# The ninth weight unit's split on GpSimd moved behind three roots, and the halves of rounds spread over a recurrence's steps

## The chip, the cores and the metric

One Trainium2 chip, eight cores, one launch of one program on all of them. The metric is the device time in microseconds of the slowest core, median of the runs.

## What is computed

Two decoder layers on x (2 x 512 tokens x 128), each with self-attention, cross-attention to 77 context tokens and a mixture of 8 experts (2 chosen) plus a shared one, every step followed by a layer normalisation. What matters here is the second layer: its self-attention is a delta-rule recurrence, its cross-attention has l2-normalised queries and keys, and its expert network is gated (nine units of gate, up and down weights).

```python
def step(S, inp):                       # L1 attention, per token, 4 heads, 32 x 64 state
    qt, kt, vt, bt = inp
    pred = jnp.einsum('bhk,bhkv->bhv', kt, S)
    vd = bt[..., None] * (vt - pred)
    S = S + kt[..., None] * vd[..., None, :]
    return (S, jnp.einsum('bhk,bhkv->bhv', qt, S))
...
o = o * rsqrt(mean(o * o) + 1e-05) * o_norm_w          # per head
x = _layernorm(x + (x + o.reshape(...) @ Wo))
x = _layernorm(x + L1_xattn(x, ctx))                   # Q = l2norm(x @ Wq + bq), a norm of its own
x = _layernorm(x + L1_ffn(x))                          # shared + 2 of 8 experts, silu(x gw) * (x uw) @ dw
```

## The kernel before

Each core owns 128 tokens. It computes all 512 tokens of its batch through layer 0 (four tiles of 128, `HT`), since the recurrence needs every earlier token, and from the recurrence's end on only its own tile (`OT`, the last). Bass is used directly: every engine has its own program in written order, and counting semaphores tie them together. So the order inside one engine's program is the schedule.

**The recurrence in chunks.** 512 tokens are 16 chunks of 32 (`NC`), four to a tile (`CT`). For each tile three rounds of small multiplications solve the chunk's triangular system: `first(t)`, `taken(t)`, `solved(t)`. Each has 16 multiplications of 64x64 by 96 columns, or in halves (`LOW`, `HIGH`: two heads each) 8. ScalarE (VectorE for tile 0) copies each round's result out of PSUM before the next round can read it. From the solved tile, `d_new(n)` and `transition(n)` make chunk n's new part of the state and its 32x32 transition; ScalarE copies the transition (`d_m`). The state then walks through the chunks: `d_step(n)` on TensorE multiplies state and transition, and VectorE adds (L1309) and hands the state to the next step. In the slot behind each step TensorE does `d_new(n + 2)`, `transition(n + 2)` and whatever `rest_of_slot(n)` holds: a half round, a whole one, the transposition of d_wo, or `keep_warm`. Steps 12 to 15 also apply the states to the own tile (`d_against_state`). `keep_warm(n, bank, w)` is n multiplications of zeros, w columns wide, whose result nobody reads; the list `W` holds their counts.

**The weight units.** The second expert network takes its fp32 weights as two fp16 halves. For unit e ScalarE casts the high half (`high_f`, L540); for units 0 to 3 VectorE makes the low half beside layer 0's experts; for units 4 to 8 ScalarE scales the staged weights (`scale_f`, L547) and GpSimd subtracts (L506). SP loads the nine units into five staging slots. Units 7 and 8 are cast and scaled by ScalarE at the end of the recurrence and behind it; unit 8's scaling follows the load of the exponential's table.

**The roots.** GpSimd's power instruction (L433, `root`) makes each inverse root: four columns for the recurrence's heads, then one column each for the normalisation of the recurrence's result, the query's l2 norm, the cross-attention's inner normalisation, its outer one, and the last. VectorE prepares the operand (L1326 for the first, L876 for the others) and waits for the root. With the first root it adds the four heads' output products (L1330), and the normalised tile is turned by TensorE (L1398), multiplied by the query weights (L1874), squared and summed by ScalarE, scaled by VectorE (L1338), and turned again (L1877) for the attention scores (L1881). Fillers stand ahead of L1398 (twelve) and ahead of L1877 (eight).

Of the kernel before, what the change touches and what calls it, by code (L numbers as in the profile page):

```python
# [25 lines left out]
OT = HT - 1  # L26
# [10 lines left out]
NE = E + 1  # L37
# [8 lines left out]
CT = P // CH  # L46
# [11 lines left out]
KB = GH * GK + GH  # L58


W = (28, 2, 4, 14, 8, 22, 4, 1, 19, 3, 3, 12, 8, 3, 17, 3, 0, 5, 6, 0, 3, 2, 4, 4, 3)


XS, WS, HS = 2.0 ** 10, 2.0 ** 6, 2.0 ** 4
# [29 lines left out]
def program(nc, a):  # L94
    ctx = ExitStack()
    with ctx:
# [114 lines left out]
        d_uw = cut(HT, GH, GV + GK)  # L211
# [43 lines left out]
        def s(name):  # L255
            if name not in sems:
                sems[name] = sem(name)
            return sems[name]
# [89 lines left out]
        BY_DVE_F = len(F_BESIDE_C)  # L348
# [34 lines left out]
        V_ONE, Y_ONE = rt[:, 0, 32:33], rt[:, 0, 36:37]  # L383
# [36 lines left out]
        def _(pool):  # L420
# [8 lines left out]
            def root(n, v, y, rows=P):  # L429

                pool.wait_ge(s("v_ready"), roots[0] + 1)
                roots[0] += 1
                nc.gpsimd.tensor_tensor(y, v, minus_half[0:rows, 0:1].to_broadcast([rows, n]), ALU.pow).then_inc(  # L433
                    s("v_root"), 1)
# [64 lines left out]
            for n, (k0, k1) in enumerate(VG):  # L499
                pool.wait_ge(s("e_side"), n + 2)  # L500
                nc.gpsimd.tensor_tensor(e_vb[:, k0:k1, :], e_vb[:, k0:k1, :], vm[:, k0:k1, :],
                                        ALU.mult).then_inc(s("e_vb"), 1)
            for e in range(BY_DVE_F, NE):

                pool.wait_ge(s("f_scaled"), e - BY_DVE_F + 1)
                nc.gpsimd.tensor_tensor(fw[:, 1, e, :], f_stage[:, e % FSLOTS, :], fw[:, 0, e, :],  # L506
                                        ALU.subtract).then_inc(s("f_split_pool"), 1)
            root(GH, rt[:, 0, 0:GH], rt[:, 2, 0:GH])
            for _ in range(4):
                root(1, V_ONE, Y_ONE)  # L510
            for g in range(NE - 1):

                pool.wait_ge(s("f_high"), g + 1)
# [5 lines left out]
        def _(act):  # L519
# [220 lines left out]
            def taken(t):  # L740
                act.wait_ge(s("d_taken_ps"), t + 1)
                nc.scalar.activation(d_g[:, t, :], ps[:, R2_BANK[t], 0:GH * 96], ACT.Copy).then_inc(s("d_taken_act"), 1)

            def solved(t):
                act.wait_ge(s("d_uw_ps"), t + 1)
                nc.scalar.activation(d_uw[:, t].rearrange("p h w -> p (h w)"), ps[:, t, 0:GH * 96],
                                     ACT.Copy).then_inc(s("d_uw"), 1)

            def transition(n):
                act.wait_ge(s("d_mt"), n)  # L750
                nc.scalar.activation(d_m[:, n, :], ps[:, (n + 1) % 2, 384:384 + GK], ACT.Copy, scale=-1.0).then_inc(
                    s("d_m"), 1)
# [9 lines left out]
            transition(4)  # L762
            first(3)
            transition(5)
            solved(2)
            transition(6)
            transition(7)
            taken(3)
            transition(8)
            transition(9)  # L770
            transition(10)
            solved(3)
            nc.scalar.activation(d_wo, ps[:, OT, 0:GH * 96].rearrange("p (h w) -> p h w", h=GH)[:, :, GV:96],
                                 ACT.Copy).then_inc(s("d_uw"), 1)
            transition(11)
            act.wait_ge(s("d_wT_ps"), 1)
            nc.scalar.activation(d_wT, ps[:, OT, 0:P], ACT.Copy).then_inc(s("d_wT"), 1)
            transition(12)
            high_f(7)
            transition(13)  # L780
            transition(14)
            scale_f(7)
            high_f(8)
# [607 lines left out]
        def _(pe):  # L1391
# [257 lines left out]
            for h in range(GH):  # L1649
                q = slice(GK * h, GK * h + GK)  # L1650
                for t in range(HT):
                    for c in range(CT):
                        n, o = 128 * t + CH * c, 128 * t
# [12 lines left out]
            for h in range(GH):  # L1666
                q = slice(GK * h, GK * h + GK)
                for c in range(CT):
                    n = P * OT + CH * c
# [45 lines left out]
            def evicted(t, stage):  # L1715

                if t == 0:
                    pe.wait_ge(s("d_tile0"), ("d_first_act", "d_taken_act", "d_uw").index(stage) + 1)
                else:
                    pe.wait_ge(s(stage), t)  # L1720

            def taken(t, heads=EACH):

                evicted(t, "d_first_act")
                ins = in_pairs(ps[:, R2_BANK[t], :], lambda h: d_L[:, HT * h + t, :], d_vb[:, t, :],
                               heads, lambda h: True, True)
                if heads[-1] == GH - 1:
                    ins.then_inc(s("d_taken_ps"), 1)

            def solved(t, heads=EACH):  # L1730

                evicted(t, "d_taken_act")
                ins = in_pairs(ps[:, t, :], lambda h: d_X[:, HT * h + t, :], d_g[:, t, :],
                               heads, lambda h: False, True)
                if heads[-1] == GH - 1:
                    ins.then_inc(s("d_uw_ps"), 1)

            def d_new(n):

                t, c = divmod(n, CT)  # L1740
                q, o = slice(CH * c, CH * c + CH), GV * (n // len(SB))
                for h in range(GH):
                    ins = mm(ps[GK * h:GK * h + GK, SB[n % len(SB)], o:o + GV], d_kq[q, t, h, :], d_uw[q, t, h, 0:GV],
                             start=(n < len(SB)), stop=(n == 0), tile_position=(CH * c, GK * h),
                             skip_group_check=True)
                return ins
# [54 lines left out]
            def rest_of_slot(n):  # L1801

                if n == 1:
                    first(3, LOW)
                elif n == 2:
                    first(3, HIGH)
                elif n == 3:
                    solved(2)
                elif n == 4:
                    taken(3, LOW)  # L1810
                elif n == 5:
                    taken(3, HIGH)
                elif n == 6:
                    keep_warm(W[18], 2, 2 * P)
                elif n == 7:
                    solved(3, LOW)
                elif n == 8:
                    solved(3, HIGH)
                elif n == 10:
                    pe.wait_ge(s("d_uw"), OT + 1)  # L1820
                    nc.tensor.transpose(ps[:, OT, 0:P], d_wo.rearrange("p h k -> p (h k)"), ident[:, :]).then_inc(
                        s("d_wT_ps"), 1)
                if n >= 9:
                    keep_warm(W[9] if n < CT * OT else W[21], 4, 2 * P)

            for n in range(1, NC - 1):
                d_step(n)
                if n + 2 < NC - 1:
                    if (n + 2) % CT == 0:
                        evicted((n + 2) // CT, "d_uw")  # L1830
                    d_new(n + 2)
                    transition(n + 2)
                elif n == CT * OT + 1:
                    pe.wait_ge(s("d_m"), NC - 2)
                    pe.wait_ge(s("d_wT"), 1)
                    d_against_state(n - 1)
                    d_against_state(n)
                else:
                    d_against_state(n)
                rest_of_slot(n)  # L1840
# [192 lines left out]
```

## Time and profile before

| what | us |
|---|---|
| median of 3 runs | 213.73 (213.08 to 215.98) |
| profiled execution | 213.62 |
| span of its slowest core (core 7) | 211.8 |
| spans of the cores | 210.4 to 211.8 |
| granted TensorE clock, mean of a core | 0.974 to 0.982 of full speed |

A span reaches from a core's first instruction to its last. Lines name the kernel's source; engines are PE (TensorE), PEld (its weight loads), DVE (VectorE), ACT (ScalarE), POOL (GpSimd), SP (SyncE). A granted clock of 0.50 is the lower of TensorE's two levels.

### The profile page before, as it was taken

What the parts mean: (1) busy time and instruction counts of PE and PEld (TensorE: products, weight loads), DVE (VectorE), ACT (ScalarE), POOL (GpSimd) and SP (SyncE); (2) the same over time, 40 slices, a digit from 0 to 9 for tenths busy, and PEclk for the clock granted to TensorE, in tenths of its full rate; (3) what the DMA queues carried; (4) which work ended last, traced back from release to release, by engine and by line L of the source; (5) the groups of instructions that cost most, each with busy time, mean ns of one, the idle gap of its engine ahead of it and who ended that gap; (6) DMA issues with size and microseconds to landing.
All of it is one profiled execution on the core that took longest, in us unless ns stands there. A gap on an engine that the chain in (4) does not pass through costs nothing.

```text
span 211.8 us, 5380 instructions; the slowest of 8 cores (210.4 to 211.8 us)
## 1 busy us (share of the span) xinstructions
PE 190.9 (90%) x2185; PEld 135.5 (64%) x2185; DVE 133.2 (63%) x399; ACT 132.8 (63%) x295; POOL 66.9 (32%) x58
## 2 busy tenths in 40 slices
PE   7999999888599999999999999899999808989892
PEld 2438966567485577667777846659875403938791
DVE  2825977767827486888989898995223041046974
ACT  2036879987631799998999986684446501505460
POOL 7300003899950000000100030507984331021461
PEclk9999999999979999999999999999999985999999
DMA  4999999303086000030303300000000000000000
GB/s 120 208 185 346 327 310 328 68 0 111 0 217 232 0 0 3 2 114 0 116 0 114 111 0 3 5 0 5 6 3 3 3 0 0 0 0 5 0 5 12
DMA packets 7377, 15.69 MB, mean 74 GB/s; under 512 B 1955, under 2 KB 4235, under 8 KB 7256
## 3 DMA queue, kind: packets, MB, share of 16 engines
q1 hardware_dynamic: 7352, 15.35, 24.4%
q8 instruction: 17, 0.28, 0.5%
q14 instruction: 8, 0.07, 0.1%
HBM read 15.28 MB, written 0.07 MB: 72 GB/s over the span
## 4 chain that ended last, share of the span: by engine, by line
PE 66%; POOL 12%; DVE 10%; ACT 6%; issue 3%; POOLq 0%; ACTq 0%; DVEq 0%
PE ps L1404 12%; PE ps L1601 11%; PE ps L1588 11%; POOL arena L439 5%; PE ps L1699 4%; POOL cwf L451 3%; PE ps L1398 2%; PE ps L1471 2%; POOL arena L446 2%; ACT arena L611 2%; PE ps L1921 2%; PE ps L1776 1%; PE ps L1684 1%; PE ps L1881 1%; POOL rt L433 1%
## 5 line engine op out<-in xcount | busy, mean ns | idle before, releaser
L1404 PE MATMUL ps<-warm 128*128 128x512 f16 (+1 forms) x183 | 45.9, 395 | 1.2 <-DVE warm L1035 1.2
L1404 PEld LDWEIGHTS ps<-warm 128*128 128x128 f16 x183 | 18.4, 105 | 19.9 <-issue 5.1
L433 POOL TENSOR_TENSOR rt<-rt,minus_half 128x1 f32<-128x1 f32 (+2 forms) x9 | 6.8, 753 | 66.2 <-DVE rt L1156 44.2
L1139 DVE SCALAR_TENSOR_TENSOR arena<-hid,arena 128x512 f16<-128x512 f32 x36 | 23.5, 687 | 6.1 <-ACT arena L665 6.0
L1601 PEld LDWEIGHTS ps<-cwf,arena 128*128 128x128 f16 x432 | 24.8, 98 | 1.9
L660 ACT ACTIVATE hid<-ps,fb 128x512 f32<-128x512 f32 x36 | 24.0, 690 | 2.3 <-PE ps L1588 2.2
L1601 PE MATMUL ps<-cwf,arena 128*128 128x128 f16 x432 | 25.4, 219 | 0.0
L1588 PE MATMUL ps<-arena,cwf 128*128 128x512 f16 x108 | 24.8, 379 | 0.0
L439 POOL TENSOR_TENSOR arena<-arena,sm 128x616 f32<-128x616 f32 x8 | 13.6, 1698 | 27.0 <-DVE sm L1102 26.9
L665 ACT ACTIVATE arena<-hid 128x512 f16<-128x512 f32 x36 | 21.8, 637 | 0.0
L1588 PEld LDWEIGHTS ps<-arena,cwf 128*128 128x128 f16 x108 | 10.3, 98 | 11.2
L611 ACT ACTIVATE arena<-ps,sm 128x77 f32<-128x77 f32 x64 | 15.0, 386 | 0.5 <-DVE sm L1097 0.5
L1543 PE MATMUL ps<-arena 128*128 128x128 f32 (+1 forms) x80 | 11.6, 300 | 2.9 <-DVE arena L1093 2.9
L506 POOL TENSOR_TENSOR arena<-arena 128x1152 f16<-128x1152 f32 x5 | 11.8, 2369 | 6.9 <-ACT arena L547 6.9
L1543 PEld LDWEIGHTS ps<-arena 128*128 128x128 f32 (+1 forms) x80 | 10.7, 210 | 3.7 <-DVE arena L1093 3.4
L1128 DVE SCALAR_TENSOR_TENSOR pre<-ps,comb,pre 128x128 f32<-128x128 f32 x40 | 11.7, 342 | 1.2 <-PE ps L1601 0.8
L1921 PE MATMUL ps<-hid,arena 128*128 128x128 f16 x162 | 10.5, 219 | 0.9 <-DVE hid L1372 0.9
L1499 PE MATMUL ps<-arena,xT 128*128 128x308 f32 x32 | 10.6, 421 | 0.0
L540 ACT ACTIVATE arena<-arena 128x1152 f16<-128x1152 f32 x9 | 10.4, 1157 | 0.0
L1921 PEld LDWEIGHTS ps<-hid,arena 128*128 128x128 f16 x162 | 9.4, 98 | 1.5 <-DVE hid L1372 1.2
L514 POOL TENSOR_TENSOR hid<-hid 128x384 f16<-128x384 f32 x8 | 7.2, 916 | 8.8 <-ACT hid L821 8.8
L1097 DVE TENSOR_REDUCE sm<-ps 128x8 f32<-128x616 f32 x8 | 6.4, 795 | 5.4 <-PE ps L1499 5.4
(294 smaller groups left out, 359.4 us busy)
## 6 DMA issues: line engine op xcount, KB each, us to landing
arena<-in_fw SPq DMA_DIRECT2D x9, 576.0 KB, 4.0
arena<-in_cw SPq DMA_DIRECT2D x5, 512.0 KB, 17.5
hid<-in_cw SPq DMA_DIRECT2D x4, 512.0 KB, 12.7
wx<-in_wxkv SPq DMA_DIRECT2D x1, 768.0 KB, 8.4
tabs<-in_tabs SPq DMA_DIRECT2D x1, 764.0 KB, 16.8
wx<-in_wxq SPq DMA_DIRECT2D x1, 512.0 KB, 11.2
wx<-in_wxo SPq DMA_DIRECT2D x1, 512.0 KB, 12.7
rows<-in_rows SPq DMA_DIRECT2D x1, 452.0 KB, 14.8
```

Of the source, the lines that this page charges most:

```text
L439: nc.gpsimd.tensor_tensor(unit(u), unit(u), per_head(u, B_RS).unsqueeze(2).to_broadcast([P, UH, CTX]), ALU.mult).then_inc(s("b_prob"), 1)
L506: nc.gpsimd.tensor_tensor(fw[:, 1, e, :], f_stage[:, e % FSLOTS, :], fw[:, 0, e, :], ALU.subtract).then_inc(s("f_split_pool"), 1)
L611: ins = nc.scalar.activation(unit(u)[:, j, :], score_ps(u)[:, j // UC, j % UC, :], ACT.Exp, bias=per_head(u, B_MAX)[:, j:j + 1])
L660: nc.scalar.activation(hid[:, g % 2, c, :], ps[:, c, :], ACT.Gelu_apprx_tanh, bias=fb1[:, g, c:c + 1], scale=1.0 / (XS * WS)).then_inc(s(" ...
L665: nc.scalar.activation(hp[:, g % 2, 0, c - 1, :], hid[:, g % 2, c - 1, :], ACT.Copy, scale=HS).then_inc(s("c_high"), 1)
L1128: ins = nc.vector.scalar_tensor_tensor(pre[:, t, :], y, by, pre[:, t, :], ALU.mult, ALU.add)
L1139: nc.vector.scalar_tensor_tensor(hp[:, g % 2, 1, c, :], hid[:, g % 2, c, :], HS, hp[:, g % 2, 0, c, :], ALU.mult, ALU.subtract).then_inc(s ...
L1404: mm(ps[:, bank, at:at + w], warm[:, 0:128], warm[:, 0:w], start=start, stop=True, skip_group_check=not start)
L1543: ins = mm(ps[:, Y_BANK[t], 0:128], b_pT[0:w, k, :], b_vo[0:w, k, :], start=(k == 0), stop=(k == XK - 1))
L1588: ins = mm(ps[:, c, :], cw[:, p, g, 128 * c:128 * c + 128], xs[:, q, :], start=(i == 0), stop=(i == 2))
L1601: ins = mm(ps[:, 4 + g % 2, 128 * t:128 * t + 128], hp[:, g % 2, p, c, 128 * t:128 * t + 128], cw[:, q, g, F0 + D * c:F0 + D * c + D], sta ...
L1921: ins = mm(ps[:, 2 + 2 * (g % 2) + up, P * c:P * c + P], fw[:, p, g, o:o + P], f_xs[:, q, :], start=(i == 0 and c == 0), stop=(i == 2), sk ...
```

## The change

On GpSimd the loop over units 4 to 8 stops at unit 7, and unit 8's subtraction is placed behind the recurrence's root and the next two. In the recurrence, solved(2) is done in two halves in steps 3 and 4, and each later half round comes one step later; the filler that stood in step 6 stands in step 7 with two multiplications for six; chunk 12's new state and transition move from step 10 to step 11; the transposition of d_wo moves from step 10 to step 11, without filler behind it; steps 9 and 13 have no filler. ScalarE's copies follow TensorE's new order, and its cast of unit 7 comes behind transition 13 and d_wT, ahead of transition 14.

```diff
-W = (28, 2, 4, 14, 8, 22, 4, 1, 19, 3, 3, 12, 8, 3, 17, 3, 0, 5, 6, 0, 3, 2, 4, 4, 3)
+W = (28, 2, 4, 14, 8, 22, 4, 1, 19, 3, 3, 12, 8, 3, 17, 3, 0, 5, 2, 0, 3, 2, 4, 4, 3)
...
-            for e in range(BY_DVE_F, NE):
+            def f_low_part(e):
 
                 pool.wait_ge(s("f_scaled"), e - BY_DVE_F + 1)
                 nc.gpsimd.tensor_tensor(fw[:, 1, e, :], f_stage[:, e % FSLOTS, :], fw[:, 0, e, :],
                                         ALU.subtract).then_inc(s("f_split_pool"), 1)
+
+            for e in range(BY_DVE_F, NE - 1):
+                f_low_part(e)
             root(GH, rt[:, 0, 0:GH], rt[:, 2, 0:GH])
-            for _ in range(4):
-                root(1, V_ONE, Y_ONE)
+            root(1, V_ONE, Y_ONE)
+            root(1, V_ONE, Y_ONE)
+            f_low_part(NE - 1)
+            root(1, V_ONE, Y_ONE)
+            root(1, V_ONE, Y_ONE)
...
             transition(5)
+            transition(6)
             solved(2)
-            transition(6)
             transition(7)
+            transition(8)
             taken(3)
-            transition(8)
             transition(9)
             transition(10)
+            transition(11)
             solved(3)
             nc.scalar.activation(d_wo, ps[:, OT, 0:GH * 96].rearrange("p (h w) -> p h w", h=GH)[:, :, GV:96],
                                  ACT.Copy).then_inc(s("d_uw"), 1)
-            transition(11)
+            transition(12)
+            transition(13)
             act.wait_ge(s("d_wT_ps"), 1)
             nc.scalar.activation(d_wT, ps[:, OT, 0:P], ACT.Copy).then_inc(s("d_wT"), 1)
-            transition(12)
             high_f(7)
-            transition(13)
             transition(14)
...
                 elif n == 3:
-                    solved(2)
+                    solved(2, LOW)
                 elif n == 4:
+                    solved(2, HIGH)
+                elif n == 5:
                     taken(3, LOW)
-                elif n == 5:
+                elif n == 6:
                     taken(3, HIGH)
-                elif n == 6:
+                elif n == 7:
                     keep_warm(W[18], 2, 2 * P)
-                elif n == 7:
+                elif n == 8:
                     solved(3, LOW)
-                elif n == 8:
+                elif n == 9:
                     solved(3, HIGH)
-                elif n == 10:
+                elif n == 11:
                     pe.wait_ge(s("d_uw"), OT + 1)
                     nc.tensor.transpose(ps[:, OT, 0:P], d_wo.rearrange("p h k -> p (h k)"), ident[:, :]).then_inc(
                         s("d_wT_ps"), 1)
-                if n >= 9:
+                elif n != CT * OT + 1:
                     keep_warm(W[9] if n < CT * OT else W[21], 4, 2 * P)
...
                 if n + 2 < NC - 1:
-                    if (n + 2) % CT == 0:
-                        evicted((n + 2) // CT, "d_uw")
-                    d_new(n + 2)
-                    transition(n + 2)
+                    if n + 2 == CT * (OT - 1):
+                        evicted(OT - 1, "d_uw")
+                    if n + 3 == CT * OT + 2:
+                        evicted(OT, "d_uw")
+                        d_new(n + 1)
+                        transition(n + 1)
+                    if n + 2 != CT * OT:
+                        d_new(n + 2)
+                        transition(n + 2)
```

## Rows read from the trace of the kernel before

**Rows 1.** The page: its span, and the granted clock (tenths) in 40 slices

```profile
span 211.8 us, 5380 instructions; the slowest of 8 cores (210.4 to 211.8 us)
...
PEclk9999999999979999999999999999999985999999
```

**Rows 2.** Chain that ended last: start us, us, engine and line

```profile
167.44 2.36 POOL arena L506
169.80 0.98 POOL rt L433
```

**Rows 3.** Timeline of core 7: start us, us, what, [idle before, releaser]

```profile
164.37 0.16 DVE L1326 SCALAR_TENSOR_TENSOR rt<-rt 128x4 f32<-128x4 f32 x1
...
164.95 0.71 PE L1862 MATMUL ps<-wdo,wx 64*128 64x128 f32 x8
...
165.92 2.75 PE L1404 MATMUL ps<-warm 128*128 128x512 f16 x12
...
170.81 1.51 DVE L1330 SCALAR_TENSOR_TENSOR pre<-ps,rt,pre 128x128 f32<-128x128 f32 x4 [6.27 <-POOL rt L433]
...
174.12 0.48 PE L1398 MATMUL ps<-ident,res 128*128 128x128 f32 x1 [5.44 <-DVE res L905]
...
174.96 0.80 PE L1874 MATMUL ps<-we,xT 128*128 128x128 f32 x2 [0.37 <-ACT xT L528]
...
175.54 3.62 PE L1404 MATMUL ps<-warm 128*128 128x512 f16 x8
...
177.01 0.35 DVE L1338 TENSOR_SCALAR cwf<-ps,rt 128x128 f32<-128x128 f32 x1 [0.66 <-POOL rt L433]
...
178.96 0.42 PE L1877 MATMUL ps<-ident,cwf 128*128 128x128 f32 x1
...
179.84 2.79 PE L1881 MATMUL ps<-cwf 128*128 128x128 f32 x20 [0.46 <-ACT cwf L803]
...
186.75 0.49 PE L1899 MATMUL ps<-we,cwf 128*128 128x128 f32 x2 [0.37 <-ACT cwf L811]
...
191.03 0.33 PE L1398 MATMUL ps<-ident,res 128*128 128x128 f32 x1
```

**Rows 4.** Windows of core 7: us, PE busy (x), clock, DMA share, GB/s

```profile
174.00:176.00 2.00, 1.52 (x5) 0.50 0.00 0
```

**Rows 5.** Timeline of core 7, a split and what overlaps it

```profile
160.67 2.37 POOL L506 TENSOR_TENSOR arena<-arena 128x1152 f16<-128x1152 f32 x1 [2.53 <-ACT arena L547]
...
162.01 0.42 DVE L1313 TENSOR_TENSOR arena<-arena,ps 128x256 f32<-128x256 f32 x1 [0.67 <-PE ps L1763]
```

**Rows 6.** Timeline of core 1, the scores

```profile
178.78 2.48 PE L1881 MATMUL ps<-cwf 128*128 128x128 f32 x20 [0.46 <-ACT cwf L803]
```

**Rows 7.** Timeline of core 7 in the last stage

```profile
194.91 1.78 POOL L514 TENSOR_TENSOR hid<-hid 128x384 f16<-128x384 f32 x2 [4.31 <-ACT hid L821]
194.99 0.86 DVE L969 CAST sm<-idx 128x8 f32<-128x8 uint32 x1
```

**Rows 8.** Timeline of core 7 in the recurrence: VectorE's steps, ScalarE's last copies

```profile
148.72 0.22 DVE L1309 TENSOR_TENSOR arena<-ps,arena 128x64 f32<-128x64 f32 x1 [0.85 <-PE ps L1776]
...
150.49 0.23 DVE L1309 TENSOR_TENSOR arena<-ps,arena 128x64 f32<-128x64 f32 x1 [0.65 <-PE ps L1776]
...
159.26 0.23 DVE L1309 TENSOR_TENSOR arena<-ps,arena 128x64 f32<-128x64 f32 x1 [0.61 <-PE ps L1776]
159.99 0.23 DVE L1309 TENSOR_TENSOR arena<-ps,arena 128x64 f32<-128x64 f32 x1 [0.51 <-PE ps L1776]
...
158.00 1.16 ACT L540 ACTIVATE arena<-arena 128x1152 f16<-128x1152 f32 x1
159.05 0.49 ACT L751 ACTIVATE cwf<-ps 128x32 f32<-128x32 f32 x2
```

**Rows 9.** Chain that ended last, the fillers ahead of and in the recurrence

```profile
138.13 4.10 PE ps L1404 x19
...
153.65 0.76 PE ps L1404 x6
```

## The prediction

> **What bounds the kernel now.** I read the page for span and clock [rows 1], then the chain that ended last, from 110 us on, then the timeline round the weakest link, last the clock in windows. The profiled execution took 213.62 us, 1.8 more than its slowest core's span of 211.8; the median of the runs is 213.73, so one stands for the other. The chain stays on TensorE through the recurrence and then leaves it: GpSimd subtracts the low part of unit 8 (the ninth) for 2.36 us and then takes the recurrence's root for 0.98 [rows 2]. The reader is to see that the root's operand was ready at 164.53 (L1326) and that the four output products which it scales end at 165.66 (L1862), while VectorE's first use of both (L1330) starts at 170.81, after 6.27 us idle [rows 3]. In GpSimd's order the root stands behind the ninth split, and the split waits for ScalarE's scaling, which follows a table load. The bound has a second price: TensorE's filler behind L1862 ends at 168.67 and it idles 5.44 us until L1398 [rows 3]. The granted clock, whole over most of the span, is 0.50 from 174 us, the lower of its levels of 1.2 and 2.4 GHz [rows 1, 4]. So the eight fillers behind L1874 take 3.62 us where twelve took 2.75, and the transposition L1877 starts at 178.96, though VectorE had finished its input (L1338) at 177.36 [rows 3].
>
> **Part 1, the split behind two roots.** The two are the last normalisations' single-column roots next in order; the four-column root of the recurrence, ahead of both, is freed with them. One GpSimd instruction moves; its wait, on `f_scaled`, is met before it starts. No load waits for it (unit 8 is the last in the staging slots), and its only reader is TensorE's last `f_hidden`, in the last 10 us. Ahead of the root stays unit 7's low part, 160.67 to 163.04 [rows 5], over 1 us before the operand. The root then runs from about 164.6 to 165.6, beside L1862, and L1330 can start at 165.7 in place of 170.81: **5.1 us**. What is late next is a tie of root (165.6) and products (165.66).
>
> From L1330 to L1398 is 3.31 us (170.81 to 174.12) [rows 3], VectorE's and GpSimd's throughout, so L1398 would start at 169.0 with the recurrence as it is, 0.3 us behind the last filler. I therefore take the clock as whole. The same kinds give the prices at whole clock: L1398 took 0.33 at 191.03 against 0.48; L1899 took 0.49 for what L1874 does in 0.80; a filler 0.215 (2.75 over twelve, less the tail of one) [rows 3]. That is 0.15 and 0.31. Behind L1874's end the chain had 3.20 us of filler (175.76 to 178.96). At whole clock the eight end 1.5 us behind it, and the squared sum, its root and the scaling, 1.60 behind it (to 177.36), become the later: 3.20 less 1.63 is **1.57**. L1877 gives 0.09. L1881 took 2.79 here and 2.48 on core 1, whose clock came back sooner against its work [rows 3, 6]: 0.31. The clock's share is 0.15 + 0.31 + 1.57 + 0.09 + 0.31 = **2.4 us**, between nothing (the clock falls all the same) and 2.5.
>
> The moved split starts where the third root ends, about 171 us, together with VectorE's L1338, which is on the chain. The trace never shows these two together. Nearest is L1313, which reads PSUM and one SBUF tensor and took 0.42 us wholly inside a split [rows 5]; against it stands L969, eight elements from SBUF to SBUF, which took 0.86 us and ended as the first of two GpSimd instructions did (1.78 us for both) [rows 7]. L1338 reads its tensor from PSUM, as L1313 does: I take 0; held to the end of the split it costs 2.4. L1340 adds two SBUF tensors and may be held for 2.4 us; VectorE has nothing to do behind it until the attention's sums, over 5 us later. The Trainium skill ("SBUF — State Buffer", section "Who interferes with whom") says that a VectorE instruction with two SBUF inputs or in a two-port mode is blocked for a whole GpSimd instruction, and one with at most one SBUF input outside those modes is not. L969 agrees with the first half and L1313 with the second; by this rule L1338 goes free and the sum stands.
>
> **Part 2, the recurrence's slots.** A round of a tile is two halves of 8 multiplications; before, step 3 holds both halves of solved(2). VectorE's adds (L1309, fourteen rows, one a step) date the steps: steps 1 and 2, with a half each, took 1.77 together (148.72 to 150.49), 0.885 each; step 12, with two fillers, 0.73 (159.26 to 159.99), which I also take as the round trip of a bare step; steps 1 to 12 together 11.27 [rows 8]. The six fillers of step 6 stand on the chain with 0.76 us [rows 9]; two remain, in step 7. The new order has one half in each of steps 1 to 6, 8 and 9 (8 x 0.885 = 7.08), two fillers in 7 and 12 (1.46), a step 10 with three fillers and no state or transition (0.73), and in step 11 two of each and a transposition (estimated 0.8 from a half step, 0.7 to 1.0). The sum is 10.1, so step 13 would be **1.1 us** earlier. Most of that isn't kept. ScalarE copies d_wT, casts a weight unit for 1.16 us (L540, 158.00) and only then copies transition 14; before, the transitions were free at 159.54 (L751 x2) [rows 8]. The transposition that d_wT copies moves from step 10 to the end of step 11, at about the same time as before, so the cast still ends near 159.1 and the copy of transition 14, now alone behind it, near 159.35. `d_against_state(12)` in slot 13 waits for it. Kept are 0.2 there and slot 13's two fillers, some 0.33: **0.5 us**, between 0 (a later cast) and 1.1. ScalarE's copy of solved(3) has the whole of step 10 to land. scale_f(7), which starts unit 7's split, comes no later than before.
>
> **Sum.** 5.1 + 2.4 + 0.5 = 8.0 us: span 203.8, time **205.6 us**. The other cores have the same chain and the same dip.
>
> **Rivals.** (a) The clock falls anyway, as 0.3 us of idle remain and the recurrence has less filler. Against it: the dip had 5.4 us of idle ahead of it [rows 3]. Gain 5.1 + 0.5: 208.0 us. (b) L1338 is held by the split, 2.4 us are lost: 208.0. For it L969, against it L1313, and the rule cited above. (c) The recurrence keeps nothing: 206.1. (d) Slower: the filler from step 6 to step 14 falls from 21 to 9 short multiplications, and the clock drops to 0.50 there, from 153.6 (step 6's filler) to the products at 165.66. Those 12.1 us are nearly all TensorE's, so this costs up to 12, and the kernel is slower than before once two thirds of them double (over 8.0); at the full price 217.7 us. Against it: from 142.2 to 153.6 us there is no filler at all [rows 9] and the clock's digits stay at 9 [rows 1]. (e) The change doesn't do what it says, the root being late for another reason: 213.6. Against it, the root starts on the very end of the split [rows 2].
>
> **How the numbers follow.** The sum with its small terms, (c) among them, 205.0 to 206.5: 0.78. (a) 0.08, (b) 0.08, (d) 0.02, (e) 0.02, cases between them 0.02. The likeliest alone leaves out over 2 in 10, so the range reaches to (a) and (b): 204.6 to 208.2. A measurement of this kernel tells 2% from no change, here 209.5 us; all but (d), (e) and a part of the rest lie below it: faster 0.95, same 0.03, slower 0.02.
>
> **What would show it.** Right: L433's root of four columns ahead of the last L506; L1330 at about 165.2; L1398 0.3 us behind the last filler, with the clock at 1.00; L1877 as soon as L1338 is done, near 171.2; steps of 0.88 with no long one, and TensorE waiting some 0.6 us for transition 14 in slot 13. Wrong: a clock of 0.50 anywhere between 150 and 180 us; L1338 longer than 0.35 us; unit 7's split still running when L1326 ends.

## The result, and the profile after

| what | before | after |
|---|---|---|
| median, us | 214.24 (4 runs, 213.08 to 215.98) | 205.34 (4 runs, 204.90 to 206.27) |
| profiled execution, us | 213.62 | 205.62 |
| span of its slowest core (core 7), us | 211.8 | 203.8 |
| spans of the cores, us | 210.4 to 211.8 | 201.8 to 203.8 |
| mean granted clock of a core | 0.974 to 0.982 | 0.992 to 1.000 |

The ratio is 0.9584 (95% interval 0.9506 to 0.9662). Both profiled executions and both spans differ by 8.0 us. Two executions further down (of e3_filler_only and e4_split_later) are read from one core that kept its clock, since others of their cores had lost it long before the change.

The page after, its span and the granted clock in 40 slices, against [rows 1]:

```profile
span 203.8 us, 5356 instructions; the slowest of 8 cores (201.8 to 203.8 us)
...
PEclk9999999999969999999999999999999999999999
```

The dip near 175 us is gone; the 6 left stands at 57 to 61 us, on core 7 alone, as before. Now the weak link on core 7, the timeline that answers to [rows 3]. In the changed kernel the line numbers are 6 higher up to the recurrence's slots (L1330 is L1336, L1404 is L1410, L1398 is L1404), and 13 higher behind them (L1877 is L1890, L1881 is L1894).

```profile
163.82 0.16 DVE L1332 SCALAR_TENSOR_TENSOR rt<-rt 128x4 f32<-128x4 f32 x1
164.06 1.01 POOL L433 TENSOR_TENSOR rt<-rt,minus_half 128x4 f32<-128x4 f32 x1 [0.79 <-DVE rt L1332]
164.40 0.72 PE L1875 MATMUL ps<-wdo,wx 64*128 64x128 f32 x8
165.23 1.51 DVE L1336 SCALAR_TENSOR_TENSOR pre<-ps,rt,pre 128x128 f32<-128x128 f32 x4 [1.25 <-PE ps L1875]
...
168.54 0.33 PE L1404 MATMUL ps<-ident,res 128*128 128x128 f32 x1 [0.42 <-DVE res L911]
...
169.56 1.89 PE L1410 MATMUL ps<-warm 128*128 128x512 f16 x8
...
170.91 2.36 POOL L506 TENSOR_TENSOR arena<-arena 128x1152 f16<-128x1152 f32 x1
170.98 0.35 DVE L1344 TENSOR_SCALAR cwf<-ps,rt 128x128 f32<-128x128 f32 x1 [0.66 <-POOL rt L433]
...
171.39 0.33 PE L1890 MATMUL ps<-ident,cwf 128*128 128x128 f32 x1
171.45 1.98 DVE L1346 TENSOR_TENSOR res<-res,rows 128x128 f32<-128x128 f32 x1
172.18 2.47 PE L1894 MATMUL ps<-cwf 128*128 128x128 f32 x20 [0.46 <-ACT cwf L809]
...
177.43 0.26 DVE L1349 RECIPROCAL rt<-ps 128x16 f32<-128x16 f32 x1 [4.00 <-PE ps L1907]
```

The root starts 0.08 us behind its operand's end, and L1336 has 1.25 us of idle ahead of it where L1330 had 6.27; its releaser is now TensorE's product and not the root. TensorE idles 0.42 us ahead of the transposition for 5.44, eight fillers take 1.89 us for 3.62, and the ninth split runs at 170.91 beside VectorE's work on the query. The window that answers to [rows 4], core 7 again:

```profile
174.00:176.00 2.00, 2.00 (x19) 1.00 0.00 0
```

The recurrence on core 7, against [rows 8]: VectorE's adds of steps 1, 4, 5, 9, 10, 13 and 14, then ScalarE's cast and its copy of transition 14, and TensorE in slot 13.

```profile
148.56 0.23 DVE L1315 TENSOR_TENSOR arena<-ps,arena 128x64 f32<-128x64 f32 x1 [0.86 <-PE ps L1782]
...
151.21 0.22 DVE L1315 TENSOR_TENSOR arena<-ps,arena 128x64 f32<-128x64 f32 x1 [0.66 <-PE ps L1782]
152.44 0.23 DVE L1315 TENSOR_TENSOR arena<-ps,arena 128x64 f32<-128x64 f32 x1 [1.00 <-PE ps L1782]
...
155.85 0.22 DVE L1315 TENSOR_TENSOR arena<-ps,arena 128x64 f32<-128x64 f32 x1 [0.67 <-PE ps L1782]
157.11 0.22 DVE L1315 TENSOR_TENSOR arena<-ps,arena 128x64 f32<-128x64 f32 x1 [1.03 <-PE ps L1782]
...
159.48 0.22 DVE L1315 TENSOR_TENSOR arena<-ps,arena 128x64 f32<-128x64 f32 x1 [0.52 <-PE ps L1782]
160.52 0.22 DVE L1315 TENSOR_TENSOR arena<-ps,arena 128x64 f32<-128x64 f32 x1 [0.82 <-PE ps L1782]
...
158.46 1.15 ACT L546 ACTIVATE arena<-arena 128x1152 f16<-128x1152 f32 x1
159.52 0.19 ACT L757 ACTIVATE cwf<-ps 128x32 f32<-128x32 f32 x1
...
159.76 0.47 PE L1769 MATMUL ps<-arena,wx 32*32 32x64 f32 x30 [0.42 <-ACT cwf L757]
```

Two steps are long, 4 (151.21 to 152.44, 1.23 us) and 9 (155.85 to 157.11, 1.26); the other steps with a half round take 0.87 to 0.92. Where the 8.0 us come from, core 7: step 1's add is 0.16 us earlier (148.56 for 148.72), before anything that was changed has acted, and L1336 starts 5.58 us earlier than L1330 did, L1890 7.57 earlier than L1877, L1894 7.66 earlier than L1881, and L1349 7.98 earlier than L1343 (185.41). Behind that nothing moved: the last normalisation's L911 starts at 201.51 us, its L905 before at 209.50, so 7.99 earlier.

### The profile page after: what moved, and what is told of

The parts are those of the page before. It is cut to its first block, busy times and chain, and to the rows that moved or that the text cites. A ratio compares the mean times of both kernels' runs of the same rounds, so it can differ in the third digit from the quotient of the medians.

```text
span 203.8 us, 5356 instructions; the slowest of 8 cores (201.8 to 203.8 us)
## 1 busy us (share of the span) xinstructions
PE 187.4 (92%) x2173; PEld 133.4 (65%) x2173; DVE 134.8 (66%) x399; ACT 133.1 (65%) x295; POOL 66.8 (33%) x58
## 4 chain that ended last, share of the span: by engine, by line
PE 67%; POOL 11%; DVE 11%; ACT 6%; issue 3%; POOLq 0%; DVEq 0%; ACTq 0%
PE ps L1607 12%; PE ps L1594 11%; PE ps L1410 11%; POOL arena L439 5%; PE ps L1705 5%; POOL cwf L451 3%; PE ps L1404 2%; PE ps L1477 2%; POOL arena L446 2%; ACT arena L617 2%; PE ps L1934 2%; PE ps L1782 1%; PE ps L1690 1%; PE ps L1894 1%; PE ps L1907 1%
## 5 line engine op out<-in xcount | busy, mean ns | idle before, releaser
L1410 PE MATMUL ps<-warm 128*128 128x512 f16 (+1 forms) x171 | 42.4, 392 | 1.2 <-DVE warm L1041 1.2
L1410 PEld LDWEIGHTS ps<-warm 128*128 128x128 f16 x171 | 16.8, 102 | 18.8 <-issue 3.7
L1594 PEld LDWEIGHTS ps<-arena,cwf 128*128 128x128 f16 x108 | 10.3, 98 | 11.2
L1549 PE MATMUL ps<-arena 128*128 128x128 f32 (+1 forms) x80 | 11.6, 299 | 2.9 <-DVE arena L1099 2.9
L1549 PEld LDWEIGHTS ps<-arena 128*128 128x128 f32 (+1 forms) x80 | 10.7, 210 | 3.7 <-DVE arena L1099 3.4
L506 POOL TENSOR_TENSOR arena<-arena 128x1152 f16<-128x1152 f32 x5 | 11.8, 2371 | 2.9 <-ACT arena L553 2.9
## 6 DMA issues: line engine op xcount, KB each, us to landing
arena<-in_cw SPq DMA_DIRECT2D x5, 512.0 KB, 16.6
```

What stands on the lines that cost most here:

```text
L1410: mm(ps[:, bank, at:at + w], warm[:, 0:128], warm[:, 0:w], start=start, stop=True, skip_group_check=not start)
L1549: ins = mm(ps[:, Y_BANK[t], 0:128], b_pT[0:w, k, :], b_vo[0:w, k, :], start=(k == 0), stop=(k == XK - 1))
L1594: ins = mm(ps[:, c, :], cw[:, p, g, 128 * c:128 * c + 128], xs[:, q, :], start=(i == 0), stop=(i == 2))
```

## The experiments

Each kernel starts from the kernel before or the changed one, as its diff says, and was timed beside the kernel before on the same chip. The ratio is to that kernel; the changed kernel's is 0.9584. "Norm to norm" below is the distance between VectorE's L911 (L905 in the kernel before) of the recurrence's normalisation and that of the cross-attention's outer one: it holds fillers, scores and attention, and is 14.5 us at whole clock.

**e1_split_only**, the kernel before with GpSimd's part of the change alone:

```diff
-            for e in range(BY_DVE_F, NE):
+            for e in range(BY_DVE_F, NE - 1):
...
-            for _ in range(4):
-                root(1, V_ONE, Y_ONE)
+            root(1, V_ONE, Y_ONE)
+            root(1, V_ONE, Y_ONE)
+            f_low_part(NE - 1)
```

> The kernel before with the GpSimd move alone; the recurrence keeps its old slots. My theory adds three terms: 5.1 us for the root, 2.4 us for the clock, 0.5 us for the recurrence. So this run should keep 7.5 us of the gain: ratio to before 0.965, the four adds of the heads (line L1330 of before) at 165.7 us instead of 170.8, and a clock of 1.00 from 170 to 180 us. Rival A: the clock stays up only because the recurrence also changed; then the clock is 0.50 at 174 us and the gain is 5.1 us (ratio 0.976). Rival B: the recurrence carries a good part of the gain, 2 us or more; then the ratio is 0.973 or above with the clock at 1.00.

Measured: 207.93 us (206.84 to 209.01), ratio 0.9696 (0.9615 to 0.9777), a gain of 3.0% or 6.5 us. Core 1, GpSimd and VectorE, and its TensorE in the window of the former dip:

```profile
163.27 1.01 POOL L433 TENSOR_TENSOR rt<-rt,minus_half 128x4 f32<-128x4 f32 x1 [1.57 <-DVE rt L1332]
164.44 1.51 DVE L1336 SCALAR_TENSOR_TENSOR pre<-ps,rt,pre 128x128 f32<-128x128 f32 x4 [1.25 <-PE ps L1868]
```

```profile
172.00:174.00 2.00, 2.00 (x20) 1.00 0.00 0
```

From the add of step 14 to L1336 it is 4.67 or 4.68 us on every core, 9.7 before: 5.0 us for the root. Norm to norm is 14.5 on every core, 16.6 to 16.9 before: 2.1 to 2.4 us for the clock. The move of one GpSimd instruction is most of the gain. The expected 7.5 us (ratio 0.965) lies inside the interval, and the two terms read from the rows add up to 7.1 to 7.4. In the profiled execution cores 1 to 7 have spans of 203.0 to 204.4; core 0 has 206.4, being over 2 us late at step 1 already, with a granted clock of 0.50 from 59.1 to 65.9 us in the first layer, before anything that was changed.

**e2_slots_only**, the changed kernel with GpSimd's old order (the diff above, undone):

> The changed recurrence with GpSimd's old order. My theory: 0.5 us of gain, ratio 0.998; the root still starts on the end of the ninth unit's split, TensorE still idles over 5 us ahead of the transposition and the clock still falls to 0.50 near 174 us. In slot 13 TensorE waits for ScalarE's copy of transition 14. Rival A: the full 1.1 us of the shorter slots arrives (ratio 0.995). Rival B: nothing arrives, since the split of unit 8 hangs on ScalarE's scaling (ratio 1.000 or above).

Measured: 214.38 us (212.21 to 215.12), ratio 0.9974 (0.9929 to 1.0019). Core 7, VectorE, then core 0, TensorE's window of the dip:

```profile
169.44 1.51 DVE L1330 SCALAR_TENSOR_TENSOR pre<-ps,rt,pre 128x128 f32<-128x128 f32 x4 [6.28 <-POOL rt L433]
```

```profile
174.00:176.00 2.00, 2.00 (x6) 0.50 0.00 0
```

From the add of step 1 to that of step 14 it is 11.2 to 11.8 us on the eight cores, 11.2 to 12.0 in the changed kernel and 12.0 to 12.5 before, but VectorE waits for the root and the clock falls as before. From the add of step 14 to L1330 it is 9.7 us, as before, so what the slots save does reach L1330; it is too little to be told from nothing in the time.

**e3_filler_only**, the kernel before with more filler behind the output products: the clock's term without the root's.

```diff
-W = (28, 2, 4, 14, 8, 22, 4, 1, 19, 3, 3, 12, 8, ...
+W = (28, 2, 4, 14, 8, 22, 4, 1, 19, 3, 3, 37, 8, ...
```

> The kernel before with 37 fillers in place of 12 ahead of the turned tile, nothing else: TensorE is kept busy over the 5.4 us in which it waited for the root. The root comes as late as before. My theory (the clock is worth 2.4 us by itself, and it fell because TensorE had nothing to do): the clock is 1.00 throughout, the eight fillers behind the query product take 1.7 us, and the ratio is 0.989. Rival A: the clock falls all the same, or filler does not count: ratio 1.000. Rival B: the filler ends behind the time at which the tile is ready and costs what it outlasts it by: ratio above 1.000. If the gain is over 3 us, the clock's share in the change was larger than my sum.

Measured: 212.38 us (median of 13), ratio 0.9889 (0.9849 to 0.9928), a gain of 2.4 us. Core 7, TensorE:

```profile
163.91 8.15 PE L1404 MATMUL ps<-warm 128*128 128x512 f16 x37
...
173.13 1.89 PE L1404 MATMUL ps<-warm 128*128 128x512 f16 x8
174.96 0.33 PE L1877 MATMUL ps<-ident,cwf 128*128 128x128 f32 x1
```

The root is as late as ever (L1330 has 6.28 us idle ahead of it), TensorE is only kept busy, and the fillers, L1877 and L1881 take what they take in the changed kernel (1.89, 0.33 and 2.47 us). From L1330 to L1343 it is 12.20 us for 14.60. So the forecast's 2.4 us is the clock's, shown alone.

**e4_split_later**, the changed kernel with the split one root further back:

```diff
             root(1, V_ONE, Y_ONE)
-            f_low_part(NE - 1)
             root(1, V_ONE, Y_ONE)
+            f_low_part(NE - 1)
```

> The changed kernel with the ninth unit's split one root later still, so that it starts with VectorE's instruction that reads two SBUF tensors behind the inner norm of the cross-attention (L1360 of the changed kernel), which is on the chain. My theory: VectorE is held until the split ends, as the addition of the bias row was off the chain in the changed kernel (1.98 us for a 0.28 us instruction): 2.0 us more than the changed kernel, ratio to before 0.968. Rival: what held it off the chain was something else; the instruction takes its 0.35 us and the time is the changed kernel's, ratio 0.958.

Measured: 210.00 us (207.57 to 228.35, 4 runs), ratio 0.9711 (0.9617 to 0.9804). This interval overlaps the changed kernel's, so the time alone shows little and the rows decide. Core 0, VectorE and GpSimd, then its TensorE at the turn behind the outer normalisation:

```profile
169.02 0.35 DVE L1344 TENSOR_SCALAR cwf<-ps,rt 128x128 f32<-128x128 f32 x1 [0.66 <-POOL rt L433]
...
169.49 0.28 DVE L1346 TENSOR_TENSOR res<-res,rows 128x128 f32<-128x128 f32 x1
178.88 2.37 POOL L506 TENSOR_TENSOR arena<-arena 128x1152 f16<-128x1152 f32 x1
178.95 2.44 DVE L1360 SCALAR_TENSOR_TENSOR pre<-z,rt,res 128x128 f32<-128x128 f32 x1 [0.66 <-POOL rt L433]
...
183.18 0.33 PE L1404 MATMUL ps<-ident,res 128*128 128x128 f32 x1 [2.22 <-DVE res L911]
```

This is the rival (b) made real. With no split beside it L1346 takes 0.28 us, for 1.98 in the changed kernel; L1360 meets the split instead and takes 2.44 us for 0.35. L1344 takes 0.35 with the split and without it. L1346 had nothing behind it, L1360 has the next normalisation: norm to norm grows to 16.6 us, by 2.1. It has a second price too: TensorE idles 2.22 us ahead of the next transposition on every core (0.13 in the changed kernel), and on cores 1, 2, 4 and 5 the clock then falls to 0.50 for 3.4 us; from this normalisation to the last one it is 20.1 to 20.5 us there, 18.9 on the others. Both held instructions read two SBUF tensors, and both end with the split: L1346 at 173.43 against 173.27, L1360 at 181.39 against 181.25. L1344 reads PSUM. That is the rule of the Trainium skill cited ahead ("SBUF — State Buffer", section "Who interferes with whom"), and the trace agrees with both its halves.

**e5_no_filler** and **e12_half_filler**, the changed kernel with none and with 6 of the twelve fillers:

```diff
-W = (28, 2, 4, 14, 8, 22, 4, 1, 19, 3, 3, 12, 8, ...
+W = (28, 2, 4, 14, 8, 22, 4, 1, 19, 3, 3, 0, 8, ...     e5: 0; e12: 6
```

> The changed kernel without the twelve fillers ahead of the turned tile: TensorE idles about 3.0 us there (165.5 to 168.5) where the changed kernel idles 0.4 and the kernel before idled 5.4. The root comes as early as in the changed kernel. If the clock falls behind this idle too, the four prices that I summed for it come back, up to 2.4 us: ratio to before 0.969. If it stays at 1.00, nothing changes: ratio 0.958. My theory says only that the fall follows idle TensorE, so either could be; I hold the fall for the likelier, at 6 in 10, since core 7 lost its clock in the cross-attention behind 1.9 us of idle.

> The changed kernel with six fillers in place of twelve ahead of the turned tile: TensorE idles 1.7 us there, between the changed kernel's 0.4, at which the clock stayed, and 3.0 without filler, behind which it fell on the cores that I read. If the clock stays on all cores, the time is the changed kernel's and half of the filler is idle work; if it falls on some, the slowest core loses 1 to 2.4 us. I take 7 in 10 that it stays on most and falls on at least none of the two slowest; expected ratio 0.958, otherwise 0.965 to 0.969.

Measured, e5: 208.57 us (207.55 to 209.32), ratio 0.9723 (0.9675 to 0.9770). e12: 211.45 us (210.22 to 212.07), beside 209.85 (209.47 to 210.22) for the changed kernel on the same chip; a ratio with an interval is not on record for it, so it is read from its cores. TensorE of e5 on core 4, then of e12 on core 7 (the first two rows) and core 0:

```profile
167.38 0.47 PE L1404 MATMUL ps<-ident,res 128*128 128x128 f32 x1 [3.01 <-DVE res L911]
...
168.81 3.62 PE L1410 MATMUL ps<-warm 128*128 128x512 f16 x8
```

```profile
169.85 0.33 PE L1404 MATMUL ps<-ident,res 128*128 128x128 f32 x1 [1.72 <-DVE res L911]
...
170.87 2.96 PE L1410 MATMUL ps<-warm 128*128 128x512 f16 x8
...
171.80 0.33 PE L1404 MATMUL ps<-ident,res 128*128 128x128 f32 x1 [1.72 <-DVE res L911]
...
172.82 1.89 PE L1410 MATMUL ps<-warm 128*128 128x512 f16 x8
```

The root is free in both kernels, and the clock falls all the same: norm to norm is 15.7 to 16.6 us on all eight cores of e5, and in e12 15.7 to 16.0 on cores 1, 3, 4, 6 and 7 and 14.5 on 0, 2 and 5. The expectation of e12, that the clock would mostly stay, missed. So freeing the root alone isn't enough to keep the clock: it takes the fillers as well, which leave 0.42 us.

**e6_cast_later**, **e7_cast_later_trim** and **e9_trim_only**: the wait of slot 13 taken away, then filler cut too, then filler alone. In e6 ScalarE's cast stands behind transition 14, and unit 7's split behind the recurrence's root, so that the later cast can't hold the root:

```diff
-            for e in range(BY_DVE_F, NE - 1):
+            for e in range(BY_DVE_F, NE - 2):
                 f_low_part(e)
             root(GH, rt[:, 0, 0:GH], rt[:, 2, 0:GH])
+            f_low_part(NE - 2)
...
-            high_f(7)
             transition(14)
+            high_f(7)
```

e7 is e6 with `W[10]` 3 to 2, `W[12]` 8 to 7 and `W[20]` 3 to 2; e9 is the changed kernel with these three cuts.

> The changed kernel with ScalarE's cast of unit 7 behind its copy of transition 14, and unit 7's split on GpSimd moved behind the recurrence's root as well. My theory: the 1.15 us cast ahead of transition 14 is what ate the shorter slots; TensorE's wait in slot 13 (0.42 us in the changed kernel) goes, step 13 falls from 1.05 us to 0.7, and all later lines come 0.4 us earlier: ratio to before 0.9565. The split of unit 7 runs beside the heads' adds, which read PSUM, and holds none of them. Rival: the step is held by its own 32 multiplications and the wait was hidden, or the split of unit 7 delays the next root (its operand is ready about when the split ends): ratio 0.958 or above.

> The same with four short trims of filler that now ends behind what it covers: two instead of three behind the last step, two instead of three ahead of the output products, seven instead of eight ahead of the turned query. My theory: 0.15 + 0.2 us on top of the last run's 0.4, ratio 0.955. Rival: the clock falls, and 2.4 us or more are lost: ratio 0.966 or above.

> The changed kernel with the filler trims alone (two for three behind the last step, two for three ahead of the output products, seven for eight ahead of the turned query); ScalarE's cast and the splits stay where the change put them. In the run with the cast behind transition 14, TensorE stood up to 0.9 us in slot 13 at d_against_state with the wait gone and nothing else to wait for; the profile calls it issue. My theory: the wait for the cast had covered that stall, which is why the removed wait gave nothing. Then without the moved cast step 13 is 1.05 us again on nearly every core, and the trims give their 0.35 us: ratio 0.0015 below the unaltered kernel's. Rival: the trims move TensorE's program by two instructions and the stall appears elsewhere, ratio at or above the unaltered kernel's.

Measured, e6: 206.87 us (205.17 to 207.28), ratio 0.9615 (0.9572 to 0.9659); e7: 207.39, ratio 0.9663 (0.9627 to 0.9699); e9: 210.08, ratio 0.9632 (0.9589 to 0.9675), with 209.85 for the changed kernel beside it. None gains. TensorE of e6 on core 7, in slots 9 and 13:

```profile
154.62 0.31 PE L1750 MATMUL ps<-arena 32*32 32x64 f32 x8 [0.43 <-issue]
159.23 0.37 PE L1770 MATMUL ps<-arena,wx 32*32 32x64 f32 x12 [0.92 <-issue]
```

The wait for the cast is gone: step 13 fell from 1.05 us to 0.73 to 0.88 on cores 1 to 4 and 6, and to 1.02 on core 0. But on cores 5 and 7 it rose to 1.66 and 1.67, with a stall of 0.92 us that no semaphore explains (the last section has what does). The changed kernel has a wait of 0.42 us at that place and no such stall.

**e8_dip** and **e10_same_count**: five fillers at the idle place near 57 us. e8 adds them to e7; e10 adds them to the changed kernel and takes five off a filler ahead of them (`W[3]` 14 to 9).

```diff
+                    if k == 4 and t == 2:
+                        pe.wait_ge(s("b_exp"), 7)
+                        keep_warm(5, 0)
```

> The last kernel, with five fillers in the cross-attention of layer 0, where core 7 idled 1.9 us in both profiles (55.6 to 57.5 us in the changed kernel) and its clock then stood at 0.50 until 61 us. The other cores did not lose theirs. My theory: the clock of core 7 stays at 1.00 there, its span falls by about 1 us to that of the others, and the time of the slowest core by 0.5 to 1 us: ratio to before 0.951. Rival: the stage is bound by ScalarE and GpSimd, so the half clock cost nothing, and the ratio stays at 0.955.

> The changed kernel with five fillers in layer 0's cross-attention and five fewer (9 for 14) ahead of the expert layer's input, so that TensorE's program counts as many multiplications as before at every line behind that point. The run with the five fillers alone had new stalls of 0.7 to 1.3 us on every core at the 32x32 products (L1664 of its text) and a clock of 0.6 behind them. My theory: such a stall is TensorE waiting for its own instructions, and its place hangs on how many lie ahead of it. Then here it is gone from L1664, the recurrence's steps are those of the changed kernel, and the time is at or below it, up to 0.5 us where core 7 was the slowest. Rival: the five fillers in the cross-attention do harm in another way, and the stalls stay at L1664: time 2 us above the changed kernel's.

Measured, e8: 208.57 us (207.50 to 211.81), ratio 0.9702 (0.9659 to 0.9744); e10: 209.66 us, ratio 0.9628 (0.9583 to 0.9673). e8, core 7, TensorE among the second layer's 32x32 products, and the window around them:

```profile
132.50 0.18 PE L1664 MATMUL ps<-wx 32*32 32x32 f32 x1 [0.87 <-issue]
```

```profile
132.00:136.00 4.00, 3.50 (x10) 0.59 0.03 6
```

In both kernels the clock near 58 us stays whole on all cores. But in e8 a stall of 0.87 us has appeared 75 us later, in code that nobody touched, with a clock of 0.59 behind it. The stall is 0.71 to 1.27 us on the eight cores, and on five of them the clock falls to 0.50 behind it; the changed kernel's TensorE has at most 0.20 us there. In e10, where the number of TensorE's instructions ahead is as in the changed kernel, it hasn't. So the place of such a stall hangs on the count of instructions ahead of it.

**e11_changed_again**, the changed kernel unaltered beside e9, e10 and e12:

> The changed kernel, unaltered, on the chip and in the rounds of the next three, which are compared with it: ratio to before 0.958 by its first measurement, 0.955 to 0.966 by that measurement's bounds.

Measured: 209.85 us (209.47 to 210.22), ratio 0.9617 (0.9546 to 0.9687), with 218.05 for the kernel before. Every kernel of this group took some 4 us longer. Their profiles show why: between 79 and 129 us every core of the four was granted a clock of 0.81 for 15 to 31 us in all, and from the first to the last add of layer 0's experts it is 42.8 to 45.3 us, 40.4 on every core of the kernel before and of the changed one in the first profiles. The ratio is that of the first measurement within its interval. No kernel here beats the changed one.

## Why the prediction was right, point by point

**The root, 5.1 us: right.** The root follows its operand, and products and root are a tie as forecast (L1336 waits for the products, 0.16 us behind the root's end). L1336 came at 165.23, against "about 165.2"; e1 shows the term alone, 5.0. That L1336 is 5.58 us earlier on core 7, against 5.1 and 0.5 in the sum, is 4.99 for the root, 0.43 for the recurrence and the 0.16 of step 1.

**The clock, 2.4 us: right,** shown from both sides: 2.40 when TensorE is kept busy and the root stays late (e3), and 1.2 to 2.1 of it lost again when the root is free and the filler gone (e5). The idle ahead of the transposition was forecast at 0.3 and is 0.42. The pieces fit as well: L1890 starts 0.06 us behind L1344's end, 7.57 us earlier than L1877, where the terms ahead of it make 7.63; at L1349 it is 7.98 against 8.0.

**The moved split: right.** L1344 went free at 0.35 us; L1346 was held for 1.98 and cost nothing. e4 shows what the same 2 us cost in a place with someone behind.

**The recurrence, 0.5 us kept: the number near on core 7 (0.43), by luck; terms of the working were mis-sized.** The times here count from a core's add of step 1. The prediction had step 13's add 1.1 us earlier, transition 14's copy 0.2 earlier, and with them slot 13 longer by 0.6.

On core 2, which has no stall, the places are nearly as forecast: step 13's add comes 0.91 us earlier (10.18 us, against the 10.1 of the sum and 11.09 before), the cast ends at 10.33 (10.27 before), and the copy of transition 14 is 0.24 earlier. But slot 13 takes 1.05 for 0.91, 0.14 more and not 0.6, and 0.77 are kept. `d_against_state` starts 0.30 earlier, and from its start to the next add it is 0.76 us for 1.23: 0.47 less, where the sum had 0.33 for the two fillers. TensorE waits 0.42 for the copy on every core, not 0.6, and by e6 this wait costs slot 13 some 0.2 to 0.3.

On core 7 the stalls of steps 4 and 9, 0.35 and 0.38 over a half step, stood in no term (before, step 4 had 0.15 of it). With them step 13 is only 0.35 earlier, and the transposition, the cast and the copy come late: the cast ends at 159.61 where the prediction has "near 159.1", the copy at 159.71 for 159.35, and `d_against_state` starts 0.25 later than before in place of 0.2 earlier. What made up for it is 0.68 less from there to the next add, in place of 0.33; 0.2 of that is a stall that the kernel before had in slot 13. The errors met on the core that sets the time; the eight cores kept 0.4 to 1.1. The bound of 1.1 and the rival (c) had room for either.

**The rivals.** (d), the clock falling in the recurrence with less filler, didn't come: the clock is whole from 150 to 180 us on all eight cores. (a) and (e) are ruled out by the profile after, (b) by L1344's 0.35. How near (a) was, e12 shows: with six of the twelve fillers it happens on five cores.

**What stays open:** why the transfers to which the stalls are tied (last section) start and last differently from core to core. That the wait on the cast covers a stall in the changed kernel is argued from e6 and from the time of one such transfer on core 7, not shown by a run.

## What to carry to other kernels

When an engine works in written order, look for the short instruction that everybody waits for behind a long one that nobody needs yet, and move that first: alone it was worth 3.0% of 4.2 here, and the reordering of many slots alone 0.3%, which can't be told from nothing. Place the long one by what stands behind the instructions that it will hold, since the same 2 us were free beside L1346 and full price beside L1360, with a lost clock on top on four cores. And count a lost clock as a second price of a long wait, but see to it that the idle time which is left is short, since freeing the root without the filler gave a part of the gain away. Where removed work brings nothing, as in e6, look at the engine's own instruction stream as well.

## What the runs showed of the hardware that was not expected

**TensorE stalls at fixed counts of instructions.** On core 7 of the changed kernel the two stalls end at 152.03 and 155.88 us; between them lie 127 multiplications and 126 weight loads. Between the two of e6 (154.62 and 159.23) it is 127 and 126 again. First the weight loads behind the stalls in the changed kernel's timeline, then windows from stall to stall, one row for the multiplications and one for the weight loads (the x is their number), of the changed kernel and of e6:

```profile
152.03 0.10 PEld L1782 LDWEIGHTS ps<-arena,cwf 32*32 32x32 f32 x2 [0.25 <-issue]
...
155.88 0.15 PEld L1749 LDWEIGHTS ps<-arena 32*32 32x32 f32 x7 [0.33 <-issue]
```

```profile
152.03:155.88 3.85, 3.69 (x127) 1.00 0.01 4
152.03:155.88 3.85, 2.79 (x126) 1.00 0.01 4
```

```profile
154.62:159.23 4.61, 3.65 (x127) 1.00 0.02 4
154.62:159.23 4.61, 2.51 (x126) 1.00 0.02 4
```

That is 253 in both, and waits that these rows don't count come on top. The stalls of TensorE's multiplications are up to 1.27 us long in these profiles, and differ between cores of one execution.

The trace also shows what TensorE waits for. The page lists a DMA queue of its own for instructions, q8, with 17 packets of 16 KB over the span; TensorE has 4346 listed instructions in it, some 256 to a packet. Below are its line on the page and two windows of the changed kernel's core 7, each of them round one such packet (their rate times their length is some 17 KB, and the windows between and around them move nothing):

```profile
q8 instruction: 17, 0.28, 0.5%
...
149.08:150.50 1.42, 1.42 (x60) 1.00 0.06 12
153.48:154.46 0.98, 0.98 (x34) 1.00 0.06 17
```

The packets end at 150.47 and 154.43 us, the stalls at 152.03 and 155.88: 1.56 and 1.45 us later. In e6 they end 1.40 and 1.41 us later, in e8 1.44. Of the 91 stalls of 0.15 us and more with the releaser "issue" that TensorE's multiplications have from 125 to 165 us, on all cores of every profile but e3's, each ends 1.28 to 1.60 us behind the end of such a packet. And the later the packet, the longer the stall: on the eight cores of the changed kernel the packet ahead of step 9 ends 4.83 to 4.91 us behind step 1's add where step 9 takes 0.89 or 0.90, 5.21 where it takes 0.99, 5.35 where 1.09, 5.39 where 1.23, and 5.87 on core 7, where it takes 1.26. The transfer of a packet takes 0.9 to 1.6 us. This ties the stalls to TensorE waiting for its own instructions, though no run changed the transfers themselves. One more packet ends at 158.30 on core 7, 1.46 us ahead of L1769's start in slot 13, so there the cast and the instructions come at the same time. The Trainium skill ("Runtime: NRT & Kernel Launch", section "Instruction fetch mechanics") says that an engine's instructions are fetched in blocks of 256 and that the cost of going from one to the next is mostly hidden. The distance and the count per packet agree; the cost is not hidden here, where some 250 instructions are issued in 3.9 us.

**The clock falls behind short idle times, on some cores and not on others.** TensorE's idle ahead of the transposition, and the cores on which the clock then fell: 0.42 us, none of eight; 1.72 us, five; 3.01 and 5.44 us, all; and 2.22 us ahead of the later transposition in e4, four. At 57 us every core idles 1.9 us ahead of twelve multiplications (L1549). In the changed kernel's profile only core 7 lost the clock there, in e11's, the same kernel, cores 0, 1, 2, 4 and 5 did. The changed kernel's core 7, then core 0:

```profile
57.49 2.79 PE L1549 MATMUL ps<-arena 128*128 128x128 f32 x12 [1.91 <-DVE arena L1099]
...
56.79 1.60 PE L1549 MATMUL ps<-arena 128*128 128x128 f32 x12 [1.90 <-DVE arena L1099]
```
